# Fused decoder layer with a top-2 mixture of experts: the lower expert's rows gathered and added during the last expert, four tile buffers

### What is the reference?

```python
xn = (x - mu) * rsqrt(var + LN_EPS) * gamma + beta
probs = softmax(xn @ Wr + br)                  # 8 experts
scores, idx = top_k(probs, 2)
full[e] = relu(xn @ W1[e] + b1[e]) @ W2[e] + b2[e]
c = relu(b1) @ W2 + b2 ;  c_total = sum of c over e
output = sum over the 2 choices of scores * (full[idx] - c[idx] + c_total)
x = layernorm(x + output)                      # residual is the unnormalised x
```

### What does the change do?

For each token the two rows are ordered by their number in `y_dram`: the lower one belongs to the lower expert. Once the first tile of the last expert is stored, GpSimd gathers the lower rows block by block, multiplies each by its score and adds the doubled input, which GpSimd itself doubles earlier. The higher rows are gathered after all tiles are stored. TensorE no longer adds the doubled input; VectorE adds the constants of a block from PSUM in an instruction of its own, then the higher row. `rows_of_y` moves ahead of the first tile and orders rows and scores too. Tile loads and tile outputs have four buffers each instead of two, the loops of SyncE, ScalarE and VectorE end twelve tiles before the last, `y_dram` is cleared during attention, the load of b2 moves to GpSimd, and ScalarE normalises three blocks of a quad instead of two.

```diff
+            pool.wait_ge(w_split, 2 * E)
+            pool.dma_start(b2_sb, b2).then_inc(b2_loaded, 16)
+            pool.tensor_tensor(xres[:, :, :], xres[:, :, :], xres[:, :, :], ALU.add).then_inc(input_doubled, 1)
-            pool.wait_ge(y_rows_ready, 1)
-            for par in range(2):
-                pool.wait_ge(y_stored[par], 16 * (N_TILES // 2 + 1))
+            for z in range(DEPTH):
+                pool.wait_ge(y_stored[z], pool.value_load(stored_by[0:1, z:z + 1], min_val=16,
+                                                          max_val=16 * (N_TILES // DEPTH + 1)))
+                pool.sem_inc(pool_seen, 1)
             pool.indirect_dma_start(yz, None, y_dram, bass.IndirectOffsetOnAxis(ap=zslot[:, 0:1], axis=0))\
                 .then_inc(z_gathered, 16)
+            def gather(k, b, landed):
+                pool.indirect_dma_start(y_all[:, k, b, :], None, y_dram,
+                                        bass.IndirectOffsetOnAxis(ap=y_row[:, k, b:b + 1], axis=0)).then_inc(landed, 16)
+            def add_low(b):
+                low = y_all[:, 0, b, :]
+                pool.wait_ge(low_gathered[b % 4], 16 * (b // 4 + 1))
+                pool.tensor_tensor(low, low, share[:, 0, b:b + 1].broadcast_to([P, D]), ALU.mult).then_inc(low_weighed, 1)
+                pool.wait_ge(low_weighed, b + 1)
+                pool.tensor_tensor(low, low, xres[:, b, :], ALU.add).then_inc(low_added, 1)
+            pool.wait_ge(input_doubled, 1)
+            for b in range(B):
+                gather(0, b, low_gathered[b % 4])
+                if b >= 2:
+                    add_low(b - 2)
+            for b in range(B - 2, B):
+                add_low(b)
+            for z in range(DEPTH):
+                pool.wait_ge(y_stored[z], 16 * (N_TILES // DEPTH + 1))
             for b in range(B):
                 if b % 4 == 0 and b >= 8:
                     rstd_of(b // 4 - 2)
-                for k in range(2):
-                    pool.indirect_dma_start(y_all[:, k, b, :], None, y_dram,
-                                            bass.IndirectOffsetOnAxis(ap=y_row[:, k, b:b + 1], axis=0))\
-                        .then_inc(gathered[b // 2], 16)
+                gather(1, b, gathered[b // 2])
...
+            def constants_in(b):
+                at = (3, 4, 5, 6, 0, 1, 2, 7)[b % 8] * 512 + b // 8 * D
+                dve.wait_ge(part_done, b + 1)
+                dve.tensor_tensor(y_all[:, 0, b, :], y_all[:, 0, b, :], banks[:, at:at + D], ALU.add).then_inc(part_read, 1)
+            dve.wait_ge(low_added, B)
+            for b in range(4):
+                constants_in(b)
             for q in range(QUADS):
-                if q:
-                    dve.wait_ge(out_ready, 2 * q)
                 for b in range(4 * q, 4 * q + 4):
-                    z = zout[:, b % 4, :]
-                    dve.wait_ge(gathered[b // 2], 16 * 4)
-                    dve.wait_ge(part_done, b + 1)
-                    dve.scalar_tensor_tensor(z, y_all[:, 0, b, :], score[:, 0, b:b + 1],
-                                             bank[3 + b % 4][:, 0:D], ALU.mult, ALU.add).then_inc(part_read, 1)
+                    z = y_all[:, 0, b, :]
+                    dve.wait_ge(gathered[b // 2], 16 * 2)
                     dve.wait_ge(part_read, b + 1)
-                    chain.link(dve.scalar_tensor_tensor(z, y_all[:, 1, b, :], score[:, 1, b:b + 1], z,
-                                                        ALU.mult, ALU.add))
+                    chain.link(dve.scalar_tensor_tensor(z, y_all[:, 1, b, :], share[:, 1, b:b + 1], z, ALU.mult, ALU.add))
                     last = dve.bn_stats(stats4[:, b % 4, :], z)
+                    if b + 4 < B:
+                        constants_in(b + 4)
...
-            with dve.Fori(0, N_TILES // 2 - 1) as t:
-                tile(2 * t, 0, 2)
-                tile(2 * t + 1, 1, 2)
-            rows_of_y()
-            tile(N_TILES - 2, 0, 1)
-            tile(N_TILES - 1, 1, 0)
+            with dve.Fori(0, LOOPED // DEPTH) as t:
+                for z in range(DEPTH):
+                    tile(DEPTH * t + z, z, 2)
+            for j in range(LOOPED, N_TILES):
+                tile(j, j % DEPTH, min(2, N_TILES - 1 - j))
```

More of the change, by code:

```diff
@@ L89, in decoder_layer @@
         RING = 3
+        DEPTH = 4
         w_ring = over(0, arena_at, "w_ring", RING * 2 * W_WORDS)[:, :].rearrange("p (z n) -> p z n", z=RING)
@@ L176, in decoder_layer @@
         off[0] = 0
-        xg = [carve(work, D) for _ in range(2)]
-        ysb = [carve(work, D) for _ in range(2)]
+        ysb = [carve(work, D) for _ in range(DEPTH)]
+        off[0] = 2048
+        xg = [carve(work, D) for _ in range(DEPTH)]
         off[0] = 0
@@ L181, in decoder_layer @@
         off[0] = 0
-        y_all = carve(arena, 2 * B * D).rearrange("p (k b d) -> p k b d", k=2, b=B)
-        yz, b2_sb, dterm = [carve(arena, D)[0:E, :] for _ in range(3)]
-        zout = carve(arena, 4 * D).rearrange("p (b d) -> p b d", b=4)
+        y_all = carve(arena2, 2 * B * D).rearrange("p (k b d) -> p k b d", k=2, b=B)
+        off[0] = 0
+        yz, b2_sb, dterm = [carve(w_raw, D)[0:E, :] for _ in range(3)]
         ctx_aug = sb("ctx_aug", [P, 2, 2, KC, AUG])
@@ L227, in decoder_layer @@
         y_row = sb("y_row", [P, 2, B], U32)
+        share, part_of = (sb(name, [P, 2, B]) for name in ("share", "part_of"))
+        stored_by = sb("stored_by", [P, DEPTH], I32)
         y_first = sb("y_first", [P, E])
@@ L236, in decoder_layer @@
         wgtT = carve(norms, B * S)[0:E, :]
-        twice = tri[:, :]
         gmax_dram = nc.dram_tensor("gmax_dram", [PAIRS, XH, 2 * S], F32, kind="Internal").ap()
@@ L292, in decoder_layer @@
         zeros_stored = sem("zeros_stored")
+        out_cleared = sem("out_cleared")
         aug_ready = sem("aug_ready")
@@ L341, in decoder_layer @@
         y_rows_ready = sem("y_rows_ready")
+        low_gathered = [sem(f"low_gathered{k}") for k in range(4)]
+        low_weighed = sem("low_weighed")
+        low_added = sem("low_added")
+        input_doubled = sem("input_doubled")
         y_copied = sem("y_copied")
@@ L354, in decoder_layer @@
         tri_ready = sem("tri_ready")
-        xg_loaded = [sem(f"xg_loaded{k}") for k in range(2)]
-        y_stored = [sem(f"y_stored{k}") for k in range(2)]
+        xg_loaded = [sem(f"xg_loaded{k}") for k in range(DEPTH)]
+        y_stored = [sem(f"y_stored{k}") for k in range(DEPTH)]
         gathered = [sem(f"gathered{k}") for k in range(PAIRS)]
         shift_ready = sem("shift_ready")
-        two_ready = sem("two_ready")
         ZERO_ROWS = N_ROWS // P // (E + 1)
+        LOOPED = N_TILES - 12
+        assert LOOPED % DEPTH == 0
         def fillers(i, s):
@@ L455, in clear_rows, with clear_out @@
                              zeros[:, :].unsqueeze(1).broadcast_to([P, ZERO_ROWS, D])).then_inc(zeros_stored, 16)
+            def clear_out(k):
+                n = N_TILES // 2
+                sp.dma_start(y_dram.rearrange("(p r) d -> p r d", p=P)[:, k * n:(k + 1) * n, :],
+                             zeros[:, :].unsqueeze(1).broadcast_to([P, n, D])).then_inc(out_cleared, 16)
             def spread_maxima(p):
@@ L474, in _ @@
                             .then_inc(xs_loaded, 16)
-                    if 1 <= STEPS * i + s <= E + 1:
+                    if 1 <= STEPS * i + s <= E + 3:
                         done(sp, {0: ("q", i, 3), 1: ("v", i, 1, 1), 2: ("k", i + 1, 1), 3: ("k", i + 1, 2)}[s])
-                        clear_rows(STEPS * i + s - 1)
+                        if STEPS * i + s <= E + 1:
+                            clear_rows(STEPS * i + s - 1)
+                        else:
+                            clear_out(STEPS * i + s - E - 2)
                     if s == 2 and i >= 2:
@@ L489, in row_of, with slots @@
                 return bass.ds(at, P)
+            sp.wait_ge(out_cleared, 32)
             sp.wait_ge(route_ready, 1)
-            ahead = [row_of(j) for j in range(2)]
+            ahead = [row_of(j) for j in range(DEPTH)]
             sp.wait_ge(scattered, 16 * 2 * B)
-            for j in range(2):
+            for j in range(DEPTH):
                 sp.dma_start(xg[j], xg_dram[ahead[j], :]).then_inc(xg_loaded[j], 16)
[L496 to L501, removed]
+            def slots(j, z, more):
                 if more:
-                    rows = row_of(j + 4)
-                    sp.wait_ge(xgT_done, j + 3)
-                    sp.dma_start(xg[par], xg_dram[rows, :]).then_inc(xg_loaded[par], 16)
+                    rows = row_of(j + DEPTH)
+                    sp.wait_ge(xgT_done, j + 1)
+                    sp.dma_start(xg[z], xg_dram[rows, :]).then_inc(xg_loaded[z], 16)
                 sp.wait_ge(y_copied, j + 1)
-                sp.dma_start(y_dram[bass.ds(j * P, P), :], ysb[par]).then_inc(y_stored[par], 16)
-            with sp.Fori(0, N_TILES // 2 - 2) as t:
-                for par in range(2):
-                    slots(2 * t + par, par, True)
```

(81 more changed lines are left out.)

### What does the profiler show before the change?

The page is one execution under the profiler, slowest core; times in us unless marked ns, Lnnn a source line. Parts: engine busy times, 40 slices in busy tenths (PEclk is TensorE's granted clock), DMA queues, the critical chain, the costliest instruction groups (busy, mean ns, idle before and its releaser), DMA issues.

```text
span 796.3 us, 15373 instructions
## 1 busy us (share of the span) xinstructions
PE 723.6 (91%) x5160; PEld 620.2 (78%) x5161; DVE 471.6 (59%) x1079; ACT 332.2 (42%) x989; POOL 240.2 (30%) x193
## 2 busy tenths in 40 slices
PE   4799999999999999997889999999999999997671
PEld 4688787888888897987789978888888888886330
DVE  3243446577868777778788455555555555554354
ACT  4566667676767666675432022122222222222011
POOL 2200000121405041232454570770374003300772
PEclk9899999999999999997968999999999999999555
DMA  8348385201110010102423252352154112100342
GB/s 305 88 165 295 130 294 178 58 15 41 41 42 28 28 54 2 61 7 85 142 80 100 92 176 71 119 171 92 60 171 145 40 40 66 39 28 21 99 146 73
DMA packets 62510, 77.41 MB, mean 97 GB/s; under 512 B 5836, under 2 KB 54520, under 8 KB 62456
## 3 DMA queue, kind: packets, MB, share of 16 engines
q1 hardware_dynamic: 53832, 47.29, 18.4%
q0 software_dynamic: 8608, 29.37, 11.6%
q10 hardware_dynamic: 16, 0.01, 0.0%
HBM read 45.04 MB, written 31.62 MB: 96 GB/s over the span
## 4 chain that ended last, share of the span: by engine, by line
PE 75%; ACT 6%; DVE 6%; issue 5%; POOL 4%; DMA 1%; another core or an unknown queue 1%; POOLq 0%; SPq 0%; DVEq 0%; ACTq 0%
PE bank L955 14%; PE bank L707 8%; PE bank L709 7%; PE bank L708 7%; PE bank L925 5%; PE bank L927 4%; PE bank L926 4%; PE bank L827 4%; PE bank L935 4%; PE bank L898 4%; PE bank L864 3%; PE bank L876 3%; ACT arena L1062 3%; POOL arena L697 2%; DMA work<-in_L_attn_Wkv_dram 1%
## 5 line engine op out<-in xcount | busy, mean ns | idle before, releaser
L955 PE MATMUL bank<-w_ring,hidT_hi 128*128 x320 | 119.8, 408 | 3.3 <-DVE hidT_lo L1587 3.3
L1180 ACT ACTIVATE hidT_hi<-bank 128x512 fp32r<-128x512 f32 x80 | 43.6, 596 | 174.6 <-PE bank L935 174.6
L1062 ACT ACTIVATE arena<-bank,negmx 128x128 f32<-128x128 f32 x256 | 91.0, 378 | 6.6 <-DVE negmx L1217 6.5
L955 PE MATMUL bank<-w_ring,hidT_lo 128*128 x320 | 83.3, 281 | 0.0
L1560 DVE TENSOR_TENSOR arena<-bank,b_rep 128x512 f32<-128x512 f32 x80 | 55.3, 692 | 39.2 <-PE bank L927 38.9
L1566 DVE TENSOR_REDUCE work<-bank 128x256 f32<-128x512 f32 x40 | 27.7, 692 | 79.4 <-PE bank L955 79.4
L955 PEld LDWEIGHTS bank<-w_ring,hidT_hi 128*128 128x128 f32 x320 | 60.1, 188 | 15.0 <-issue 4.0
L925 PE MATMUL bank<-w_ring,xgT_hi 128*128 x160 | 66.7, 417 | 4.6 <-DVE xgT_lo L1579 2.8
L1223 DVE RECIPROCAL rinv<-rsum 128x8 f32<-128x8 f32 x32 | 6.5, 203 | 95.9 <-ACT arena L1062 91.2
L927 PE MATMUL bank<-w_ring,xgT_lo 128*128 x160 | 62.9, 393 | 0.0
L926 PE MATMUL bank<-w_ring,xgT_hi 128*128 x160 | 62.5, 390 | 0.0
(11 more groups left out here) (243 smaller groups left out, 1902.4 us busy)
## 6 DMA issues: line engine op xcount, KB each, us to landing
xg_dram<-zeros SPq DMA_DIRECT2D x9, 2176.0 KB, 8.6
w_raw<-in_L_ffn_W_dram POOLq DMA_DIRECT2D x16, 1024.0 KB, 6.4
work<-xg_dram SPq DMA_DIRECT2D x40, 128.0 KB, 2.0
y_dram<-work SPq DMA_DIRECT2D x40, 128.0 KB, 1.7
b_rep<-in_L_ffn_b_dram POOLq DMA_DIRECT2D x8, 512.0 KB
work<-gmax_dram SPq DMA_DIRECT2D x14, 256.0 KB, 3.6
arena<-in_x_dram SPq DMA_DIRECT2D x8, 256.0 KB, 2.7
xres<-in_x_dram SPq DMA_DIRECT2D x1, 2048.0 KB, 15.4
```

The costliest lines, as they stand in the source:

```text
L955: last = pe.matmul(o, l, r, start=c == 0 and l is both[0], stop=c == FC - 1 and l is both[0])
L1062: last = nc.scalar.activation(probs[:, n % 2, h * S:(h + 1) * S], ps_score[:, h * S:(h + 1) * S], ACT.Exp, bias=negmx[:, n % 2, h:h + 1], ...
```

### What were the times without the change?

| what | us |
|---|---|
| device time, median of 3 | 795.53 |
| profiled execution: device time | 798.12 |
| profiled execution: span | 796.3 |
| TensorE busy (share of span) | 723.6 (91%) |
| VectorE busy | 471.6 (59%) |
| ScalarE busy | 332.2 (42%) |
| GpSimd busy | 240.2 (30%) |

### What happened to the run time?

New time over old: 0.973, so faster.

The changed kernel takes 773.78 us (median of four runs, 772.59 to 775.16) against 795.68 us of the kernel before on the same chip: a ratio of 0.973, 95% interval 0.971 to 0.976. It is 21.9 us faster; 788 us (778 to 797) had been predicted, so the direction was right and the gain three times the forecast one.

The account below looks back on a forecast made before the run. GpSimd's lower rows, then VectorE's tail, were to bound the end: start at 702 to 709 us, 46 us of blocks, 39 us of tail, span 787 to 794; less 0.8 us to the median, 788 us, range 778 to 797.

Parts of the forecast that it names:

- three terms of the sum: Last expert's tiles to the end: lower rows start at 702 to 709 us, take 46 us, then 39 us to the end.
- The 20 us: Old tail after the tiles: 16 of the 32 gathers, 20 us, taken out and moved into GpSimd's idle 51.34 us.
- GpSimd's lower rows, not the last tile, would set the end: End of the expert tiles: lower rows done at 748 to 755 us, well after the last tile.
- four buffers buy next to nothing: Expert tiles: TensorE has no room to gain, so four buffers bring next to nothing.
- The start: Last expert's first tile stored: experts 5 and 6 have three or four tiles of 6.7 us, start at 702 to 709 us.
- The block: GpSimd's lower rows: gather 1.25, two products of 0.68, gaps 0.25, together 2.85 us; 16 blocks 46 us.
- The new tail: After the lower rows: 4.3 us, three quads at 8.0 on VectorE, last quad 7.6, 3.3 to the end: 39 us.
- The stated way to the other side: GpSimd's lower rows: five tiles in experts 5 and 6, or 1 us products, end near 762 us, time 800; slower 0.17.
- The row numbers: VectorE's row numbers from 718.64 us hold up the last tiles by some 2 us, which leave the critical path.

### Why was the prediction wrong: the mechanism held, and three terms of the sum were too large?

The forecast was 788 us, in a range of 778 to 797; measured are 773.8 us, from 795.7 before. The main cause of the gain is that the gathers of the lower expert's rows, with their weighing, run on an idle GpSimd beside the last expert's tiles instead of after them. With everything else of the change kept and the lower rows started only after the last tile, the kernel took 810.5 us against 773.8, slower than before the change (ratio 1.021). What the overlap removes from the old tail is the pace of the 32 gathers: with 16 of them simply left out, the kernel before took 778.8 us instead of 794.4. The prediction had both: that gathers, put there at 20 us, leave the tail for idle time, and that the work put in their place is longer. The 20 us were worth 15.6 in that run.

The profiled executions show where the time went. From GpSimd's load of the last expert's bias (at 670.33 us before and 666.66 after) to the first gather after the last tile it takes 66.5 us before and 68.6 after, and from that gather to the end 59.5 and 35.6. With 16 gathers left out of the kernel before, this last part took 42.1 us. So of the 23.9 us by which it is shorter some 17 go with the gathers (among them some 3 us of two waits of VectorE, told in the last section); the other 6.5 go with the rebuilt tail (a quad takes 6.9 us instead of the 8.7 of that run), which no run isolates.

That GpSimd's lower rows, not the last tile, would set the end was also right. Started two tiles later, they made the kernel 786.0 us; shortened to 1.78 us a block by leaving out the addition, they made it 767.9 us, and only then did GpSimd wait for the last tile's store. In the changed kernel as it is, the first higher gather comes 6.9 us after that store lands.

That four buffers buy next to nothing agrees with the traces, though no run changed them alone: from the end of expert 4 to the output of tile 36 it takes 41.1 us before (670.33 to 711.45) and 41.0 after (666.66 to 707.68).

What failed is the size of the sum, in three terms. Counted from GpSimd's load of the last expert's bias:

| term | predicted | measured |
|---|---|---|
| to the first lower gather | 31.7 to 38.7 (702 to 709 us) | 27.2 (666.66 to 693.85) |
| lower rows, 16 blocks | 46 | 41.4 (693.85 to 735.24) |
| from there to the end | 39 | 35.6 (735.24 to 770.8) |
| sum | 116.7 to 123.7 | 104.1 |

For 788 us, with the 0.8 us by which the span before exceeded the median, the sum needs a start 33.5 us after that load. By that start the terms are too large by 6.3, 4.6 and 3.4 us.

- **The start.** Experts 5 and 6 were estimated at three or four tiles together; they have two. The store that released GpSimd is that of tile 33, the third after expert 4's end. VectorE's outputs of tiles 31, 32 and 33 in the changed kernel:

```profile
672.76 0.69 DVE L1616 TENSOR_REDUCE work<-bank 128x256 f32<-128x512 f32 x1 [1.91 <-PE bank L996]
...
680.97 0.69 DVE L1616 TENSOR_REDUCE work<-bank 128x256 f32<-128x512 f32 x1 [1.91 <-PE bank L996]
...
687.64 0.69 DVE L1616 TENSOR_REDUCE work<-bank 128x256 f32<-128x512 f32 x1 [1.91 <-PE bank L996]
```

With a third tile the start would have come at about 33.9 us (27.2 and a tile of 6.7), so the early end of the range was some 2 us too early for its own count, which hid part of the error. With the wait put two tiles later the kernel took 786.0 us, near the 788 that was predicted; that is luck, since for four tiles the prediction's own sum ends at 794.

- **The block.** The two operations came out as estimated: 0.62 us for the product and 0.74 for the addition, together twice 0.68. Too large was the gather, taken at 1.25 us with 0.30 of issue, and 0.25 of gaps besides: here the gather takes 0.98, the product starts 0.02 us behind it, and all gaps of a block are 0.24, so a block is 2.58 us against 2.85. The Trainium skill, GPSIMD Engine Reference, section 3.1, gives 4497 ns for a two-input addition of 2,048 elements; this trace has 4.6 us for a two-input subtraction of 128x2048, which agrees.
- **The new tail.** VectorE was given 8.0 us for each of the first three quads from its old instructions; they take 6.9. The last quad, from its first instruction to ScalarE's end, takes 7.0 us (760.45 to 767.44) instead of 7.6. An addition of the constants costs 0.41 us instead of the 0.47 of the product that it replaces, and the instruction after it starts before its record ends, so a block takes 1.18 us (741.08 to 742.26 in the chain) where it took 1.36 before. In the last quad, whose constants are already added, it takes 0.85.

The stated way to the other side (five tiles, or products of 1 us) did not occur on either count.

The row numbers, worked out before the first tile, shorten the tiles by 2.3 us, as predicted (2). In the changed kernel that is off the path, as the prediction said, since the path leaves the tiles at tile 33. In the kernel before, where the end of the tiles binds, moving them alone gave 3.8 us (ratio 0.995, 0.993 to 0.997): 2.3 in the tiles, and a shorter tail, where one of two waits of VectorE with no releaser in the profile was gone. One execution of each was profiled, so that the move removed this wait is not shown.

### What carries over to other kernels?

When an engine's serial work after a loop is split by what it needs, the part that needs only early results can run in the loop's idle time, and it may even grow: here 41 us of GpSimd work replaced 20 us of gathers, and the kernel still gained 22 us. The price to work out is then the time from the first moment at which the data allow the start to the end of the moved work, so the data-dependent start (here, in which tile the last expert begins) deserves as much care as the cost of a block: here it was the larger error. After such a move look at which of the two ends last; here it is the moved work by 6.9 us, and making it shorter gained another 5.9 us in a run that left part of it out (767.9 us).

### What did the runs show of the hardware that was not expected?

Gathers that GpSimd issues back to back beside the tiles, one each 1.25 us, made VectorE and ScalarE stand still, in waits for which the profile shows no releaser. With GpSimd's products left out of the changed kernel, VectorE stood for 9.7 and 6.5 us and ScalarE for 18 us with 16 such gathers, and the kernel took 785.0 us, 11 us more than with the slower, spaced chain (773.8). With the products left out too, but each gather awaited before the next, the standstill was gone. At 1.78, 2.58 and 3.0 us from gather to gather there was no such wait. So the products between the gathers do not only cost time: they space them. The spacing alone does not decide it: in the tail of the changed kernel the first eight higher gathers follow each other at 1.25 us (735.24 to 744.02), and there is no such wait.

Two such waits of VectorE, 2.8 and 2.3 us, stand in the tail of the kernel before too, during its 32 gathers; there are none in the run with half of those gathers nor after the change. They lie on the chain that ended last: the root behind the last gather waits 3.07 us for VectorE (it starts at 782.01), so by this trace some 3 us of the old tail are not the gathers' own pace.

What the engines wait for is open. A fetch of code behind the gathers was the first thought. Leaving the loops four tiles from the end instead of twelve, with the products left out, moved nothing (783.9 us), and the two queues that carry instructions have no packet in the standstill of that run; but the profile does not say for which engines they are, and ScalarE's wait began just at the exit of its loop. The Trainium skill, DMA: Bandwidth & Descriptors, section "Issuing engines are not separate DMA queues", says that transfers started by different engines run on the same 16 DMA engines and interleave. No run here shows that this is what holds the two engines up: in 5 us of the train without the products (700 to 705 us) the gathers' queue took 36.7% of those engines' time.
